# Entries and tails of two attention stages reordered, and FP4 products rounded with one VectorE pass fewer

## The chip, the cores and the metric

One Trainium2 chip, all 8 cores. Each core runs the same program on one batch row (512 tokens of 128 features); the weights go to every core and the cores never talk to each other. The time is that of the slowest core, in device microseconds, the median of the runs. Engines: PE is TensorE, DVE is VectorE, ACT is ScalarE, POOL is GpSimd, SP issues DMAs.

## The reference, cut to what matters

Six residual sublayers follow each other, each ahead of a layer norm: a relu MLP, an attention with 16 heads (64 wide, keys and values from a latent of 32), the MLP again, a gated FFN in FP4, an attention with 16 heads of 8, and the same FP4 FFN again.

```python
x = x + 0.5 * _L0_ffn_ref(_layernorm(x), W1, b1, W2, b2)                 # stage 0
x = x + _L0_attn_ref(_layernorm(x), Wq, Wkv_down, Wk_up, Wv_up, Wout)    # stage 1, "latent"
x = x + 0.5 * _L0_ffn_ref(_layernorm(x), W1, b1, W2, b2)                 # stage 2
x = x + 0.5 * _L1_ffn_ref(_layernorm(x), w_gate, w_up, w_down)           # stage 3, FP4
x = x + _L1_attn_ref(_layernorm(x), W_attn, W_proj)                      # stage 4, with decay
x = x + 0.5 * _L1_ffn_ref(_layernorm(x), w_gate, w_up, w_down)           # stage 5, FP4

def fp4_quant_dequant(x):        # blocks of 16
    scale = max(|block|) / 6.0 (at least 1e-12)
    idx = searchsorted([0.25, 0.75, 1.25, 1.75, 2.5, 3.5, 5.0], |x / scale|)
    return [0, 0.5, 1, 1.5, 2, 3, 4, 6][idx] * sign(x) * scale

h = silu(fp4_linear(x, w_gate)) * fp4_linear(x, w_up)   # 352 wide
return fp4_linear(h, w_down)    # both operands of each product go through fp4_quant_dequant
```

The attention of stage 4 multiplies the softmax by a fixed decay matrix before the values. Both attentions are causal.

## The kernel before, in words

Everything stays in SBUF. The 512 tokens are 4 tiles of 128, treated as two halves of two tiles each. Each engine runs its own list of instructions in a fixed order, written out by hand; semaphores tie the lists together, and nothing is planned at run time.

**Attention** (`att_tensor`, `att_scalar`, `att_vector`, `att_gpsimd`, `att_sync`, `att_sync_all`). The 16 heads are 4 groups of 4. A group has 10 units of scores, 5 for each pair of heads, so there are 40 units (`ALL_UNITS`). At step n PE computes the scores of unit n into bank n % 5 (`natural`, lines L457 and L466, the second adds the mask). DVE takes maxima of finished units in three reductions for each 5 units (`top`, L731, L734/L735, L737), ACT exponentiates with row sums (`exps`, L625). Five steps later PE transposes the unit's probabilities (`turn_unit`, L485), into two banks used in turn, and either ACT (L635) or DVE (L748 in stage 1, L750 with the decay in stage 4) copies them out; what ACT copied in stage 4 POOL multiplies by the decay (L845). Once per group PE multiplies with the values (`values`, L513), DVE takes the reciprocals of the sums (`inverse`, L756), ACT widens them (`widen`, L645), PE turns them (`spread`, L523), ACT copies (`copy_spread`, L652) and DVE normalises (L769). `att_output` (L607) is the output product. The last units are followed by these steps of the last group alone, at steps given by `inverse_at` and `LAST_STEP`: the tail.

**The entry.** Scores need each query and key split in a rounded high part and a low rest, stacked on 96 partitions as high, low, high (or high, high, low). Before the first unit, PE makes the projections (L528 in stage 1, L532 in stage 4), ACT copies the high part (L659, L663), DVE subtracts for the low part (L777, L782), and SP sends three DMAs for each operand which put the parts on their partitions (`stack` in stage 1, L869 and L873; `kst` and `qpair` in stage 4, L890 and L893). In stage 4 the keys are then masked head by head by ACT (two heads of group 0, L669) and POOL (all others, L834). Idle products of the identity (`warm`, L188) stand on PE in some places, 3 of them ahead of the first unit in stage 1 and 14 in stage 4 (`WARM["rows"]`).

**FP4** (`fp4_quantise`). For x (128 wide) and for the product h (352 wide) of each half, two tiles at a time, DVE runs: block maxima (L986), scale (L990), reciprocal (L994), x / scale (L997), exponent bits by a mask (L1003), the exponent kept at 1 or over and multiplied by 1.5 * 2^22 (L1008), add it (L1012), subtract it (L1015), multiply by the scale (L1018). Each step waits for the step before it by a count of `s.dq`. The order on DVE in stages 3 and 5 is: quantise x of half 1, product (L1036) and quantisation of half 0, the same of half 1, residuals. ACT takes the two silus of each half (L964) and copies the turned product (L972, L973).

## Time and profile before

| what | value |
|---|---|
| median of 3 runs | 235.07 us (234.48 to 235.34) |
| the profiled execution | 234.92 us |
| its slowest core (core 0), first to last instruction | 233.2 us |
| the other cores | 227.7 to 232.6 us |
| mean granted PE clock, core 0 | 0.947 |
| mean granted PE clock, cores 1 and 7 | 0.978 |
| stretch of stage 1 on core 0, first projection to the last output product | 24.6 to 96.4 us |
| stretch of stage 4 on core 0, likewise | 137.7 to 201.3 us |
| DVE's maximum of the first unit of a pair (L731, 128x512), mean | 683 ns |
| product quantisation of stages 3 and 5 on DVE | 116.4 to 130.0, 212.7 to 226.2 us |

A page of the profile gives for each engine the busy time, the granted clock of PE in 40 slices, and the chain of work that ended last. A timeline has for each merged entry its start, its length, the engine, line and operation, and in brackets how long the engine was idle before and what released it. Where several instructions are merged (x2), the length is that of all of them with the last one's latency.

### The profile page before, as it was taken

How to read it: one execution, taken by the hardware profiler on the slowest of the kernel's cores; microseconds unless marked ns; L12 is line 12 of the kernel's file. 1: busy time of each engine (PE TensorE's matmuls, PEld its weight loads, DVE VectorE, ACT ScalarE, POOL GpSimd, SP SyncE). 2: the span in 40 equal slices, each digit the busy share in tenths (PEclk: the TensorE clock that was granted, in tenths of full speed). 3: DMA queues.
4: the chain of work that ended last, by engine and by line, in shares of the span. 5: the costliest groups of instructions: out<-in, count | busy, mean ns of one | idle time of the engine just before them, and what ended most of it. 6: DMA issues, size and time to landing. Idle time of an engine off the chain costs nothing.

```text
span 233.2 us, 4657 instructions; the slowest of 8 cores (227.7 to 233.2 us)
## 1 busy us (share of the span) xinstructions
PE 193.1 (83%) x1757; PEld 154.0 (66%) x1757; DVE 158.6 (68%) x410; ACT 120.8 (52%) x380; POOL 47.3 (20%) x65
## 2 busy tenths in 40 slices
PE   0797879987799887979997788888888897897955
PEld 0587366766587666769776667676666675875844
DVE  2216867977869781528899632688695957489980
ACT  2242337994987962148221424689696966312201
POOL 4505056000000000121100112595423222110000
PEclk9999797999999999999999799689999999999985
DMA  4652099994000000000000004500000000000001
GB/s 100 173 127 73 22 165 130 131 127 142 3 3 0 3 1 0 3 3 1 0 0 0 3 0 122 149 3 1 3 1 3 0 3 0 3 0 3 1 0 45
DMA packets 8598, 9.02 MB, mean 39 GB/s; under 512 B 1728, under 2 KB 5888, under 8 KB 8576
## 3 DMA queue, kind: packets, MB, share of 16 engines
q1 hardware_dynamic: 7088, 7.41, 17.2%
q10 hardware_dynamic: 1488, 1.31, 1.9%
q8 instruction: 14, 0.23, 0.4%
q14 instruction: 8, 0.07, 0.1%
HBM read 3.74 MB, written 0.26 MB: 17 GB/s over the span
## 4 chain that ended last, share of the span: by engine, by line
PE 46%; DVE 25%; ACT 14%; issue 6%; DMA 4%; POOL 2%; SPq 2%; POOLq 0%; ACTq 0%; DVEq 0%
PE banks L485 13%; ACT probs L625 8%; PE banks L513 8%; PE banks L457 6%; PE banks L264 4%; PE banks L954 2%; DVE nrm L226 2%; PE banks L466 2%; ACT arena L635 2%; POOL rstd L219 2%; DVE arena L986 2%; PE banks L528 2%; DVE arena L1015 2%; DVE arena L1012 2%; DVE arena L997 2%
## 5 line engine op out<-in xcount | busy, mean ns | idle before, releaser
L625 ACT ACTIVATE probs<-banks,nmax 128x256 f32<-128x256 f32 (+3 forms) x128 | 65.8, 534 | 7.1 <-DVE nmax L731 4.8
L485 PE MATMUL banks<-ident,probs 128*128 128x128 f32 x304 | 49.8, 286 | 11.3 <-ACT probs L625 9.4
L485 PEld LDWEIGHTS banks<-ident,probs 128*128 128x128 f32 x304 | 34.7, 146 | 16.9 <-ACT probs L625 13.7
L219 POOL TENSOR_TENSOR rstd<-ve,half_neg 128x2 f32<-128x2 f32 x12 | 8.3, 698 | 116.7 <-DVE ve L212 116.7
L188 PE MATMUL banks<-ident 128*128 128x128 f32 x250 | 30.0, 275 | 0.0
L188 PEld LDWEIGHTS banks<-ident 128*128 128x128 f32 x250 | 29.2, 192 | 1.0 <-issue 0.2
L625 ACT ACTIVATION_READ_ACCUMULATOR probs<-banks,nmax 128x1 f32 x128 | 27.4, 214 | 0.0
L635 ACT ACTIVATE arena<-banks 128x512 f32<-128x512 f32 x24 | 14.3, 597 | 19.4 <-PE banks L485 18.9
L734 DVE TENSOR_REDUCE nmax<-banks 128x2 f32<-128x768 f32 x16 | 15.3, 954 | 11.8 <-PE banks L466 11.6
L457 PE MATMUL banks<-stack,qpair 96*128 96x128 f32 (+2 forms) x64 | 21.1, 400 | 2.3 <-ACT probs L625 1.3
L457 PE MATMUL banks<-kst,stack 96*128 96x128 f32 (+2 forms) x64 | 21.3, 399 | 1.4 <-DMA stack<-qpair 1.3
L737 DVE TENSOR_REDUCE nmax<-banks 128x2 f32<-128x1024 f32 x16 | 19.4, 1215 | 4.3 <-PE banks L466 4.3
L466 PE MATMUL banks<-mask,ident_b 128*128 128x256 bf16 (+1 forms) x80 | 21.9, 274 | 0.0
L748 DVE COPY arena<-banks 128x512 f32<-128x512 f32 x27 | 18.2, 678 | 4.5 <-PE banks L485 4.3
L248 ACT ACTIVATE nT<-banks 128x256 f32<-128x256 f32 x12 | 4.7, 388 | 28.7 <-PE banks L242 28.6
L750 DVE TENSOR_TENSOR arena<-banks,decay 128x512 f32<-128x512 f32 (+1 forms) x29 | 17.5, 605 | 1.9 <-PE banks L485 1.6
L845 POOL TENSOR_TENSOR arena<-arena,decay 128x512 f32<-128x512 f32 x11 | 13.9, 1271 | 23.1 <-ACT arena L635 23.1
L731 DVE TENSOR_REDUCE nmax<-banks 128x2 f32<-128x512 f32 x16 | 10.9, 683 | 7.2 <-PE banks L466 7.2
L226 DVE TENSOR_SCALAR nrm<-x,mv,rstd 128x128 f32<-128x128 f32 x24 | 8.5, 456 | 8.6 <-POOL rstd L219 8.6
L466 PEld LDWEIGHTS banks<-mask,ident_b 128*128 128x128 bf16 x80 | 8.1, 101 | 9.4 <-issue 5.4
L457 PEld LDWEIGHTS banks<-stack,qpair 96*128 96x128 f32 x64 | 11.1, 206 | 4.5 <-ACT probs L625 2.1
L457 PEld LDWEIGHTS banks<-kst,stack 96*128 96x128 f32 x64 | 10.8, 197 | 4.5 <-issue 2.2
(130 smaller groups left out, 311.1 us busy)
## 6 DMA issues: line engine op xcount, KB each, us to landing
stack<-qpair SPq DMA_DIRECT2D x9, 256.0 KB, 6.9
stack<-qpair SPq DMA_DIRECT2D x6, 128.0 KB, 3.4
decay<-in_decay SPq DMA_DIRECT2D x1, 640.0 KB
kst<-split SPq DMA_DIRECT2D x3, 192.0 KB, 3.4
qpair<-split SPq DMA_DIRECT2D x3, 192.0 KB, 3.7
w<-in_L_ffn_W SPq DMA_DIRECT2D x2, 256.0 KB, 5.0
probs<-in_L_attn_Wq ACTq DMA_DIRECT2D x1, 512.0 KB, 4.5
probs<-in_L_attn_Wout ACTq DMA_DIRECT2D x2, 256.0 KB, 4.7
```

Source lines behind the costliest of these rows:

```text
L188: pe.matmul(k.bank[bank][:, 0:P], k.ident[:, :], k.ident[:, :], start=True, stop=True)
L457: pe.matmul(out[:, c:c + w], queries(g, j, i), keys(g, j, w), start=(h, i, c) == pieces[0], stop=False)
L466: pe.matmul(diagonal, k.ident_b[:, :], mask, start=False, stop=True).then_inc(s.nat, 1)
L485: last = pe.transpose(out[:, n * P:(n + 1) * P], k.probs[:, g % 2, 2 * (pair % 2) + h, b * P:(b + 1) * P], k.ident[:, :])
L513: last = pe.matmul(out[h * 32:(h + 1) * 32, i * P:(i + 1) * P], val, k.turned[:, g % 2, h, c:c + P], start=first, stop=final)
L625: last = act.activation(k.probs[:, g % 2, head, at:at + w], src[:, c:c + w], ACT.Exp, bias=k.nmax[:, g % 2, i, head:head + 1], accum_out=k ...
L635: act.activation(turn_places(k.turned[:, g % 2], pair % 2, v, latent), turn_source(k.bank[TURNS[m % 2]], v, latent), ACT.Copy).then_inc(s. ...
L734: dve.tensor_reduce(own[:, 2, :], k.banks[:, 1:3, P:4 * P], AX, ALU.max, negate=True)
L737: last = dve.tensor_reduce(own[:, 3, :], k.banks[:, 3:5, :], AX, ALU.max, negate=True)
L748: dve.tensor_copy(out, src).then_inc(s.by_dve, 1)
L750: dve.tensor_tensor(out, src, decay_places(k, v), ALU.mult).then_inc(s.by_dve, 1)
L845: pool.tensor_tensor(own, own, decay_places(k, v), ALU.mult).then_inc(s.dc, 1)
```

## The change

- **Entries.** The first operands no longer go through DMA. Weights repeated three times (`wq_first`, `w_first`, filled by ACT) let one product with 96 output rows lay the parts on their partitions; ACT copies all 96 rows, DVE subtracts on the low 32. In stage 1 this is done for heads 0 and 1, in stage 4 for group 0. The full projections come after these on PE, ACT and DVE. The DMAs of what was made this way go away; those of the other heads and groups stay, behind the full projections. In stage 4 ACT's key masking stands ahead of its copies of the full projections. The idle products of `WARM["rows"]` are 0 in both stages.
- **Stage 1, moved work.** The output weights (PE, ACT) and two passes on the FP4 weights (DVE, L1358 and L1361) go into the loop; the buffers of the former move from `probs` to the second half of `arena`; POOL's memset of `v5` goes behind its rounding of the weights.
- **Tails.** For units 36 to 39 `exps(n)` stands ahead of ACT's copies; the last maximum is two reductions of 512 instead of one of 1024; unit 39 is turned into bank 4; `inverse` of the last group stands one step earlier; in stage 1 ACT widens before its copy of unit 37, and the second half of the output product of groups 0 to 2 goes behind `spread`; in stage 4 unit 37 is copied by ACT and multiplied by POOL.
- **FP4 product.** ACT makes `low`, a copy of x / scale times 2^-22. DVE turns the exponent bits into 1.5 * 2^e in one pass, and then runs three scalar_tensor_tensor instructions where L1008, L1012, L1015 and L1018 stood. x itself is quantised as before.

The diff, cut to its core:

```diff
-            norm=12, natural=1, relu=8, rows=(14, 3))
+            norm=12, natural=1, relu=8, rows=(0, 0))
+LAST_TOPS = (1, 2, 2, 3, 4)
+TAIL = ALL_UNITS - 4
+def turn_bank(m):
+    return 4 if m == ALL_UNITS - 1 else TURNS[m % 2]
 def inverse_at(g):
     if g == NG - 1:
-        return LAST_STEP - 2
+        return LAST_STEP - 3
@@ turned_by_act
-    return m % UNITS in (1, 3, 7) and m < ALL_UNITS - 4
+    return m % UNITS in (1, 3, 7)
@@ att_tensor
         if u == 0:
-            if latent:
-                pe.wait_ge(s.qst[g % 2], 48 * (g // 2 + 1))
...
+            if g == 0:
+                pe.wait_ge(s.first_l, 2)
+                pe.wait_ge(s.kl if latent else s.kz, 1)
+    def first_rows(w, bank):
+        pe.matmul(k.bank[bank][0:ROWS, :], w.rearrange("p a c -> p (a c)"), k.nT[:, :],
+                  start=True, stop=True).then_inc(s.first, 1)
     if latent:
         pe.wait_ge(k.ld_rest, 16 * 3)
-        project(0, PROJECT_BANKS[latent][0])
+        first_rows(k.wq_first[:, 0, :, :], FIRST_BANKS[0])
         latent_rows()
-        project(1, PROJECT_BANKS[latent][1])
-        output_weights()
+        first_rows(k.wq_first[:, 1, :, :], FIRST_BANKS[1])
+        for g in range(2):
+            project(g, PROJECT_BANKS[latent][g])
     else:
+        for i in range(2):
+            first_rows(k.w_first[:, i, :, :], FIRST_BANKS[i])
-        if latent and n == 1:
+        if latent and n == 2:
+            pe.wait_ge(s.ql, 1)
+            output_weights()
+        if latent and n == 3:
             all_values()
-        if latent and n in (LAST_STEP - 4, LAST_STEP - 3):
-            att_output(pe, k, s, latent, n - LAST_STEP + 4, range(NG - 1))
+        if latent and n == LAST_STEP - 4:
+            att_output(pe, k, s, latent, 0, range(NG - 1))
+    if latent:
+        spread(NG)
+        att_output(pe, k, s, latent, 1, range(NG - 1))
+        values(NG - 1, 0)
@@ att_scalar
+    def first_rows(i, own):
+        act.wait_ge(s.first, i + 1)
+        act.activation(own, k.bank[FIRST_BANKS[i]][0:ROWS, :], ACT.Copy).then_inc(s.first_h, 1)
     else:
+        first_rows(0, k.kst[0:ROWS, 0, :])
+        first_rows(1, k.qpair[0:ROWS, 0, :])
+        act.wait_ge(k.row_masks, 1)
+        mask_keys()
         project_all(0, s.pk, s.kh, PROJECT_BANKS[latent][0])
         project_all(2, s.q, s.qh, PROJECT_BANKS[latent][1])
         all_values()
     for n in range(-2, LAST_STEP):
+        if TAIL <= n < ALL_UNITS:
+            exps(n)
+        if latent and n == ALL_UNITS:
+            widen(NG - 1)
@@ att_vector
+    def last_top(n):
+        h = n - (ALL_UNITS - 2)
+        dve.wait_ge(s.nat, n + 1)
+        last = dve.tensor_reduce(k.nmax[:, (NG - 1) % 2, T - 1, G - 2 + h:G - 1 + h], k.bank[3 + h], AX, ALU.max,
+                                 negate=True)
+        last.then_inc(s.mx, 1)
+    def first_rows(i, lo):
+        dve.wait_ge(s.first_h, i + 1)
+        rows = slice(LD, 2 * LD) if latent or i else slice(2 * LD, ROWS)
+        dve.tensor_tensor(lo[rows], k.bank[FIRST_BANKS[i]][rows, :], lo[rows].bitcast(F32),
+                          ALU.subtract).then_inc(s.first_l, 1)
+        if latent and n in (PAIR_UNITS, UNITS):
+            weights(2 + n // PAIR_UNITS)
@@ FP4
+DOWN = 2.0 ** -22
+def fp4_lower(act, k, s, a):
+    for n in range(HT):
+        own = slice(n * FI // BLK, (n + 1) * FI // BLK)
+        act.wait_ge(s.dq, STEPS[unit_h(a)] + 7 + n)
+        act.activation(k.hquant[a].low[:, own, :], blocks(k.h[:, a, :, :])[:, own, :], ACT.Copy, scale=DOWN)\
+           .then_inc(s.low, 1)
@@ fp4_gate, between the silus of half 1
+        if a == 1 and n == 0:
+            fp4_lower(act, k, s, 0)
@@ fp4_quantise, for the product
+            dve.tensor_scalar(q.mg[:, i, :].bitcast(U32), xn[:, i, :].bitcast(U32), 0x7F800000, 0x00400000,
+                              ALU.bitwise_and, ALU.bitwise_or).then_inc(s.dq, 1)
+            dve.wait_ge(s.low, HT * (unit - unit_h(0)) + h + 1)
+            dve.scalar_tensor_tensor(xn[:, i, :], q.mg[:, i, :], 1.5, q.low[:, i, :], ALU.max, ALU.add)\
+            dve.scalar_tensor_tensor(xn[:, i, :], q.mg[:, i, :], 1.5, xn[:, i, :], ALU.max, ALU.subtract)\
+            dve.scalar_tensor_tensor(out[:, i, :], xn[:, i, :], -1.0 / DOWN,
+                                     q.scale[:, i].unsqueeze(2).to_broadcast([P, nb, BLK]), ALU.mult, ALU.mult)\
@@ gated, ACT
-                for h in HALVES:
-                    fp4_copy_product(act, k, s, h)
+                fp4_copy_product(act, k, s, 0)
+                fp4_lower(act, k, s, 1)
+                fp4_copy_product(act, k, s, 1)
```

## Rows read from the trace of the kernel before

**Rows 1.** Page, busy us, share and instructions of each engine.

```profile
PE 193.1 (83%) x1757; PEld 154.0 (66%) x1757; DVE 158.6 (68%) x410; ACT 120.8 (52%) x380; POOL 47.3 (20%) x65
```

**Rows 2.** Chain that ended last, first product quantisation of stage 3: start, us, what.

```profile
120.14 0.51 DVE arena L1008 x2
120.64 0.87 DVE arena L1012 x2
```

**Rows 3.** Groups by shape: names, shapes, count | busy us, mean ns | idle, releaser.

```profile
L1008 DVE TENSOR_SCALAR arena<-arena 128x352 f32<-128x352 f32 x8 | 2.4, 336 | 0.0
L1012 DVE TENSOR_TENSOR arena<-arena 128x352 f32<-128x352 f32 x8 | 3.8, 519 | 0.0
L1012 DVE TENSOR_TENSOR arena<-arena 128x128 f32<-128x128 f32 x8 | 1.9, 284 | 0.0
L822 DVE TENSOR_TENSOR x<-banks,x 128x256 f32<-128x256 f32 x4 | 1.7, 421 | 0.6 <-PE banks L607 0.5
L1045 DVE SCALAR_TENSOR_TENSOR x<-banks,x 128x256 f32<-128x256 f32 x4 | 1.7, 420 | 5.0 <-PE banks L954 5.0
```

**Rows 4.** Timeline of stage 3: start, us, engine, line, operation [idle before, releaser].

```profile
118.70 0.93 DVE L997 TENSOR_TENSOR arena<-arena 128x352 f32<-128x352 f32 x2
119.17 0.46 ACT L964 ACTIVATE arena<-banks 128x352 f32<-128x352 f32 x1 [1.60 <-PE banks L931]
```

**Rows 5.** Timeline, entry of stage 4.

```profile
138.63 1.02 PE L532 MATMUL banks<-nT,wq 128*128 128x512 f32 x2
138.83 0.60 ACT L663 ACTIVATE split<-banks 128x512 fp32r<-128x512 f32 x1 [1.28 <-PE banks L532]
139.48 1.05 PE L542 MATMUL banks<-wv,nT 128*128 128x128 f32 x8
142.78 1.34 ACT L669 ACTIVATE stack<-kst,hmask 96x512 fp32r<-96x512 f32 x2 [1.42 <-DMA kst<-split]
144.65 0.50 PE L457 MATMUL banks<-stack,qpair 96*128 96x256 f32 x2 [0.99 <-DMA qpair<-split]
146.04 0.47 ACT L625 ACTIVATE probs<-banks,nmax 128x256 f32<-128x256 f32 x1 [1.93 <-DVE nmax L731]
```

**Rows 6.** Timeline, entry of stage 1.

```profile
27.83 1.02 PE L528 MATMUL banks<-nT,wqk 128*128 128x512 f32 x2
29.52 0.69 DVE L777 TENSOR_TENSOR qpair<-banks,qpair 128x512 fp32r<-128x512 f32 x1 [0.17 <-ACT qpair L659]
30.13 0.73 DVE L1358 TENSOR_SCALAR wmg<-wn 128x1120 uint32<-128x1120 uint32 x1
31.99 0.50 PE L457 MATMUL banks<-kst,stack 96*128 96x256 f32 x2 [1.26 <-DMA stack<-qpair]
33.38 0.47 ACT L625 ACTIVATE probs<-banks,nmax 128x256 f32<-128x256 f32 x1 [2.85 <-DVE nmax L731]
35.69 0.37 ACT L625 ACTIVATE probs<-banks,nmax 128x128 f32<-128x128 f32 x1 [1.13 <-DVE nmax L735]
```

**Rows 7.** Timeline, tail of stage 1.

```profile
83.62 0.69 DVE L748 COPY arena<-banks 128x512 f32<-128x512 f32 x1 [0.16 <-PE banks L485]
84.22 1.21 DVE L737 TENSOR_REDUCE nmax<-banks 128x2 f32<-128x1024 f32 x1
85.93 0.66 PE L485 MATMUL banks<-ident,probs 128*128 128x128 f32 x4 [0.85 <-ACT probs L625]
92.72 0.65 PE L523 MATMUL banks<-ident,rspread 128*128 128x128 f32 x4 [1.20 <-ACT rspread L645]
```

**Rows 8.** Timeline, tail of stage 4.

```profile
193.29 0.66 PE L485 MATMUL banks<-ident,probs 128*128 128x128 f32 x4 [1.06 <-ACT probs L625]
198.04 1.52 PE L513 MATMUL banks<-arena,v 128*32 128x128 f32 x48
```

**Rows 9.** PE in 2 us windows: window, length, busy (count), granted clock, DMA share, GB/s.

```profile
148.00:150.00 2.00, 1.61 (x8) 0.50 0.62 148
```

**Rows 10.** Timeline, end of stage 5: the second half's product is turned.

```profile
225.94 1.51 PE L944 MATMUL banks<-ident,arena 128*128 128x128 f32 x6 [2.71 <-DVE arena L1018]
```

More of the change, by code:

```diff
@@ L114, in __init__ @@
         self.out = sem(f"l{i}_out")
+        self.first = sem(f"l{i}_first")
+        self.first_h = sem(f"l{i}_first_h")
+        self.first_l = sem(f"l{i}_first_l")
         self.qst = [sem(f"l{i}_qst{j}") for j in range(2)] if i == 1 else None
@@ L470, in turn_unit @@
         g = pair // 2
-        out = k.bank[TURNS[m % 2]]
+        out = k.bank[turn_bank(m)]
         pe.wait_ge(s.ex, needs_scores(m) + 1)
@@ L556, in att_tensor @@
         all_values()
-    warm(pe, k, 2, WARM["rows"][latent])
+    warm(pe, k, 0, WARM["rows"][latent])
     for n in range(LAST_STEP):
@@ L578, in att_tensor @@
                     values(g, a)
-        if latent and n in (LAST_STEP - 4, LAST_STEP - 3):
-            att_output(pe, k, s, latent, n - LAST_STEP + 4, range(NG - 1))
-        if n == LAST_STEP - 2:
+        if latent and n == LAST_STEP - 4:
+            att_output(pe, k, s, latent, 0, range(NG - 1))
+        if not latent and n == LAST_STEP - 2:
             values(NG - 1, 0)
-    spread(NG)
+    if latent:
+        spread(NG)
+        att_output(pe, k, s, latent, 1, range(NG - 1))
+        values(NG - 1, 0)
+    else:
+        spread(NG)
     values(NG - 1, 1)
@@ L635, in copy_turned @@
         act.activation(turn_places(k.turned[:, g % 2], pair % 2, v, latent),
-                       turn_source(k.bank[TURNS[m % 2]], v, latent), ACT.Copy).then_inc(s.by_act, 1)
+                       turn_source(k.bank[turn_bank(m)], v, latent), ACT.Copy).then_inc(s.by_act, 1)
     def widen(g):
@@ L714, in att_scalar @@
                 copy_spread(g + 1)
-        if 0 <= n < ALL_UNITS:
+        if 0 <= n < TAIL:
             exps(n)
         if latent and n == 0:
+            before_values()
+        if latent and n == 1:
             all_values()
-    widen(NG - 1)
+    if not latent:
+        widen(NG - 1)
     copy_spread(NG if latent else 1)
@@ L772, in project @@
         dve.wait_ge(s.qh, g + 1)
-        wait(dve, s.qst[g % 2], 48 * (g // 2))
         if g == 2:
             dve.wait_ge(s.qst_second, 48)
+        if g == 3:
+            dve.wait_ge(s.qst[1], 48)
         c = 2 * (g % 2)
@@ L792, in att_vector @@
             weights(step)
-        project(0, PROJECT_BANKS[latent][0])
+        first_rows(0, k.stack[:, 0, :])
         latent_rows()
-        project(1, PROJECT_BANKS[latent][1])
-        for step in range(3, 5):
-            weights(step)
-    else:
+        first_rows(1, k.stack[:, 1, :])
+        for g in range(2):
+            project(g, PROJECT_BANKS[latent][g])
+    else:
+        first_rows(0, k.kst[:, 0, :])
+        first_rows(1, k.qpair[:, 0, :])
         project_all(0, s.kh, s.kl, PROJECT_BANKS[latent][0])
@@ L981, in fp4_quantise @@
     tiles = tuple(enumerate((slice(0, nb), slice(nb, 2 * nb))))
-    n = STEPS * unit
+    n = STEPS[unit]
+    product = unit >= unit_h(0)
     for h, i in tiles:
@@ L1140, in build @@
         k.hquant = [quant_buffers(2 * FI), quant_buffers(2 * FI)]
+        for q in k.hquant:
+            q.low = low
         k.xquant = [quant_buffers(HT * D), quant_buffers(HT * D)]
@@ L1280, in score_weights @@
                 scores = k.bank[SCORE_BANKS[odd]][:, 0:H // 2 * LD].rearrange("p (g n c) -> p g n c", g=NG, n=G // 2)
+                act.activation(k.wq_first[:, odd, :, :], scores[:, 0, 0, :].unsqueeze(1).to_broadcast([P, 3, LD]),
+                               ACT.Copy, scale=float(HD) ** -0.5)
                 act.activation(k.wqk[:, 0, :].rearrange("p (n c o) -> p o n c", o=2, n=G // 2)[:, odd],
@@ L1297, in output_weights @@
                 act.wait_ge(pe_w, 3)
-                act.activation(k.wvo[:, :, :].rearrange("p g d -> p (g d)"), k.bank[3][:, :], ACT.Copy)\
+                act.activation(k.wvo[:, :, :].rearrange("p g d -> p (g d)"), k.bank[VALUES][:, :], ACT.Copy)\
                    .then_inc(act_w, 1)
@@ L1312, in _ @@
                            k.bank[4][:, 0:(FT - 1) * P], ACT.Copy).then_inc(act_w, 1)
-            for w, c, scale in ((k.wq5, 0, float(HD2) ** -0.5), (k.wk5, D, 1.0)):
+            for i, (w, c, scale) in enumerate(((k.wk5, D, 1.0), (k.wq5, 0, float(HD2) ** -0.5))):
+                act.activation(k.w_first[:, i, :, :], wattn[:, c:c + LD].unsqueeze(1).to_broadcast([P, 3, LD]),
+                               ACT.Copy, scale=scale)
                 act.activation(w[:, 0:LD], wattn[:, c:c + LD], ACT.Copy, scale=scale)
@@ L1435, in output_weights @@
                     j, g = h % G, h // G
-                    last = pe.matmul(k.bank[3][j * LD:(j + 1) * LD, g * D:(g + 1) * D],
+                    last = pe.matmul(k.bank[VALUES][j * LD:(j + 1) * LD, g * D:(g + 1) * D],
                                      wvT[rows, h // 2, :], wout[rows, h // 2, :], start=True, stop=True)
```

108 lines of the change are left out of this document (63 added, 45 removed).

## The prediction

> **What bounds the kernel now.** I read the page first. PE is busy 83% of the span, DVE 68%, ACT 52% [rows 1], yet no engine is the bound throughout; the six stages follow each other strictly, so I took the chain of waits next and went stage by stage. In the two FP4 stages the chain is DVE alone, from the first product of half 0 to the last rounding of half 1: the two tiles of each step follow each other without a gap, 0.51 us for a tensor_scalar step of two tiles, 0.87 us for a step with two tensors [rows 2]. The same pattern stands four times in the trace (two halves, stages 3 and 5). In the attentions the chain changes engine every half microsecond among PE, ACT and DVE; there only the start (the entry) and the end (the tail) have waits that one can name. So I price these in the timeline: the DMA ahead of the first scores, and the idle times of PE in the tails. The sum is made on the profiled execution, whose slowest core has 233.2 us of span and 1.72 us around it, 234.92 in all; that is 0.15 below the median of 235.07.
>
> **FP4 products.** DVE loses one instruction per tile. What stood as mask, max-and-multiply, add, subtract, multiply (five) becomes mask-and-or, and three scalar_tensor_tensor (four). The mask with a second operation added stays a tensor_scalar; the one removed is also a tensor_scalar, 336 ns by itself [rows 3] and 0.51 us for two on the chain [rows 2]. The other three change from tensor_tensor to scalar_tensor_tensor with both tensors f32 in SBUF. The trace has no such instruction. The nearest pair reads one operand from PSUM: 420 ns as scalar_tensor_tensor, 421 ns as tensor_tensor, same shape [rows 3]. So I take no difference. From below: nothing speaks for less than a tensor_tensor. From above: half the rate. A tensor_tensor costs (519 - 284) / (352 - 128) = 1.05 ns per column [rows 3], so half the rate adds 0.37 us to each of 24 instructions, 8.9 us.
>
> The Trainium skill (Vector Engine (DVE) Microarchitecture Reference, section "Points that are easy to get wrong") states that the scalar_tensor_tensor shape with two non-bf16 SBUF sources halves throughput, as both read ports are consumed. By it the sum would be the rival "half rate" below; no row here shows this combination, and the pair of rows with a PSUM source neither bears it out nor excludes it.
>
> DVE also gains a wait, on ACT's lowered copy. ACT's copy of 128x352 should take what its silu of that shape takes, 0.46 us [rows 4]. For half 1 ACT is idle. For half 0 the copy stands behind the first silu of half 1, which starts at 119.17 and ends at 119.63, while x / scale of the first tile is ready at about 119.2 [rows 4]. So the two copies end at about 120.1 and 120.55, and DVE wants them where L1008 starts now, 120.14, and a quarter microsecond or more later [rows 2]: at most 0.05 to 0.1 us late. Behind these copies stands the second silu, which DVE needs only at its next product, three microseconds later. Gain per stage: 2 x 0.51 - 0.07 = 0.95, for two stages **1.9 us**. PE's turning of half 0 stays behind its idle products and starts late, but DVE doesn't wait for it; its cover is the whole quantisation of half 1.
>
> **Entry of stage 4.** Now the scores start at 144.65, released by DMA, and the first exponential at 146.04 [rows 5]. After: a projection takes 0.85 us on PE (138.63 to 139.48, [rows 5]). Two first products, two full ones and the values fill PE from 137.8 to 142.1. ACT copies at 138.83 and 139.68, 0.60 each, then masks for 1.34 to 141.6, and only then copies the full projections, to 142.8. DVE follows with its second subtraction to about 143.6, and the first maximum is queued behind it: this is a wait that replaces part of the DMA's. The maximum takes 0.7 (683 ns in the table), so the first exponential starts at 144.4. Gain **1.6 us**, not the 2.5 that the scores gain (144.65 to 142.1). The DMAs of groups 1 to 3 start three microseconds before the place they have now ends, so what POOL masks from them comes no later. The 14 idle products had filled the wait for DMA; real products fill it now.
>
> **Entry of stage 1.** The third projection ends at about 28.9 [rows 6]. Its ACT copy and DVE subtraction end at 30.2, as they do now for group 1 [rows 6]; PE meanwhile makes two full projections, to about 30.7. So scores start 1.3 us before 31.99. But again two copies and two subtractions of 0.69 [rows 6] stand ahead of the first maximum, so the exponentials start at about 32.75 instead of 33.38, and the second ones, now held by values and clock to 35.69, about a microsecond earlier. On a core whose PE clock is still at the lower level all five products pass at half speed and the gain goes to nothing. I take 0.8. Against it: two passes on FP4 weights move from DVE's idle time into the loop, where DVE is nearly full (0.73 us [rows 6] each; cost 0 to 1.5, I take 0.3, as PE and ACT also wait for each other there). Net **0.5 us**.
>
> **Tail of stage 1.** PE waits 0.85 for exponentials of late units at 85.93 and 1.20 for the widened sums at 92.72 [rows 7]. Both are addressed, 2.05 in all. Not all of it comes: DVE's first half maximum now stands ahead of a normalisation of 0.69 and a copy of 0.69 [rows 7] that frees a bank for PE, and two reductions of 512 cost about 0.15 more than the one of 1.21 [rows 7]. The second wait should go whole, as sums are now inverted a step earlier and 1.34 us of output product stand behind the spread; of the first hardly anything, and a third of a microsecond is lost to the later copies. **0.9 us**, bounds 0 and 2.05.
>
> **Tail of stage 4.** PE waits 1.06 at 193.29 for the exponentials of unit 36 [rows 8], which ACT ran behind a copy. That goes. Unit 37's extra pass on POOL should end before PE needs it for the last values, which now start at 198.04 [rows 8] and then at about 197.1. **0.9 us**, bounds 0 and 1.06 plus the shorter waits behind it, say 1.5.
>
> **Sum.** 1.9 + 1.6 + 0.5 + 0.9 + 0.9 = 5.8 us. 235.07 - 5.8 = 229.3; I say **229.2**. The granted clock is kept as it is. PE falls to the lower of its two levels (1.2 of 2.4 GHz) for some microseconds in the opening of stage 4 (granted 0.50 [rows 9]) and at the end of stages 3 and 5, after 2.71 us without work [rows 10]; that gap shrinks by a microsecond.
>
> **Rivals.**
> - *Half rate.* Each scalar_tensor_tensor pays 0.37 us more: 24 of them, all on the chain, 8.9 us. 229.2 + 8.9 = 238.1. It decides for slower from 5.8 / 24 = 0.24 us each. For it: both sources f32 in SBUF, a form the trace has not. Against it: the equal pair [rows 3] and that tensor_tensor reads the same two tensors at 1.05 ns per column. Chance 0.08.
> - *The entries give nothing.* The loops take the head start back, as the first units are not what limits a loop in which three engines hand over to each other, or a clock at the lower level eats it. Then 229.2 + 2.1 = 231.3. For it: maxima are queued behind the new subtractions, idle products are gone. Chance 0.17.
> - *The clock stays up.* Shorter gaps spare the fall of the clock in the opening of stage 4 and at the end of stages 3 and 5. The last turn takes 1.51 us at the lower level [rows 10], and at the other about a third less; with the output products behind it and four turns in stage 4 that is 1 us a place, 3 in all: 226.2. For it: the faster cores have such stretches less often already (mean granted clock 0.978 on cores 1 and 7, 0.947 on core 0). Against it: a gap of 1.7 us stays. Chance 0.15.
> - *The change does less than it says*: ACT's copies come late and DVE waits for them in each half, which eats the 1.9, and the tails give half: 229.2 + 1.9 + 0.9 = 232.0. Chance 0.05.
>
> The forecast has 0.55. All but half rate are faster by over 0.5%, about 1.2 us, which a measurement of this kernel can tell from no change. Range: the forecast's own is 227.5 to 231, the clock's case and the lost entries widen it to 225.5 to 232.5, which leaves half rate out. Some of each rival may come at once; I give 0.88 for faster, 0.04 for the same, 0.08 for slower.
>
> **What would show it.** In the changed trace, the three scalar_tensor_tensor steps should last 0.87 us for two tiles, with at most 0.1 us of idle DVE before the first; a pair of 1.6 us is half rate. First exponentials should start 1.6 us earlier after the layer norm in stage 4, about 0.6 in stage 1, with DVE's maximum just behind its second subtraction. PE should pass from the last turn to the spread without a wait in stage 1. Wrong would be: entries that begin earlier but loops that end as late as now, a third long stretch at granted 0.50, or POOL's multiplication of unit 37 as the releaser of the last values.

## The result and the profile after

The changed kernel takes 227.9 us in the median (four runs, 225.4 to 235.5) against 235.2 for the kernel before; the ratio is 0.960, 95% interval 0.950 to 0.970. A repeat of the same kernel, beside seven runs of the kernel before, gave 225.75 (225.4 to 226.3) against 234.54, ratio 0.962 (0.959 to 0.965). In some executions of either kernel two or more cores are granted a lower clock for tens of microseconds (two of those first four, 229.4 and 235.5, are such), so every ratio here is formed from the other executions, and the profile shown is that of the repeat. The change gives 9.0 us (234.54 x 0.0383), where I had forecast 5.8. Both medians lie in the stated range of 225.5 to 232.5, 1.3 and 3.5 us below 229.2; the repeat lies below the 227.5 to 231 that I had given the forecast itself.

Its page, to be read against [rows 1]: busy time, share of the span and instructions of each engine, then the granted clock in 40 slices.

```profile
span 224.0 us, 4619 instructions; the slowest of 8 cores (220.2 to 224.0 us)
PE 187.5 (84%) x1731; PEld 148.7 (66%) x1731; DVE 157.3 (70%) x407; ACT 127.3 (57%) x397; POOL 48.8 (22%) x66
PEclk9999699999699999999999999799999999999995
```

The busy sums say little. DVE is busy 1.3 us less and ACT 6.5 us more, yet the span is 9.2 us shorter. The time went out of waits, so I read by landmarks: starts of instructions in the timeline that exist in both kernels, as the difference between two such starts, median over the eight cores.

| stretch | before | changed | gain |
|---|---|---|---|
| stage 1, second half's rstd to first exponential (entry) | 12.6 | 10.5 | 2.1 |
| stage 1, first to last exponential (loop) | 52.3 | 53.0 | -0.6 |
| stage 1, last exponential to stage 2's rstd | 10.8 | 9.5 | 1.3 |
| stage 3, second rstd to stage 4's first rstd (FP4) | 19.35 | 18.41 | 0.94 |
| stage 4, first to second rstd | 3.8 | 3.3 | 0.5 |
| stage 4, second rstd to first exponential (entry) | 10.9 | 8.7 | 2.2 |
| stage 4, first to last exponential (loop) | 47.9 | 46.7 | 1.1 |
| stage 5, its second rstd to the end (FP4 and output) | 21.5 | 20.6 | 0.9 |

The rows sum to 8.5; the rest is the step from the median core to the slowest. The 0.5 between stage 4's two rstds is not the change's: in both kernels this stretch takes 2.75 us on every core whose PE clock is not at the lower level there, and 3.3 to 4.3 on the others, which are six of eight before, four in the repeat and seven in the changed kernel's first profile. A finer reading takes the start of a unit's first exponential. In stage 1 before and after, unit 15 starts 31.2 and 29.9 us behind the second rstd, unit 20 at 39.9 and 39.1, unit 39 at 64.9 and 63.4. The head start of 2.1 has shrunk to 0.8 by unit 20, and the 1.5 at unit 39 has the tail's first part in it. These are medians over cores of two kinds, which the section on the loop takes apart.

### The profile page after: what moved, and what is told of

Same layout as the page of the kernel before. It is cut to its first block, busy times and chain, and to the rows that moved or that the text cites. A ratio compares the mean times of both kernels' runs of the same rounds, so it can differ in the third digit from the quotient of the medians.

```text
span 227.6 us, 4619 instructions; the slowest of 8 cores (221.8 to 227.6 us)
## 1 busy us (share of the span) xinstructions
PE 195.7 (86%) x1731; PEld 155.7 (68%) x1731; DVE 157.1 (69%) x407; ACT 127.4 (56%) x397; POOL 48.6 (21%) x66
## 4 chain that ended last, share of the span: by engine, by line
PE 52%; DVE 23%; ACT 14%; issue 5%; DMA 3%; POOL 2%; SPq 0%; ACTq 0%; DVEq 0%
PE banks L496 13%; PE banks L524 9%; ACT probs L655 7%; PE banks L468 6%; PE banks L193 5%; PE banks L269 3%; PE banks L996 2%; PE banks L558 2%; PE banks L636 2%; PE banks L1019 2%; ACT arena L665 2%; POOL rstd L224 2%; PE banks L477 2%; PE banks L279 2%; DVE arena L801 2%
## 5 line engine op out<-in xcount | busy, mean ns | idle before, releaser
L496 PE MATMUL banks<-ident,probs 128*128 128x128 f32 x304 | 51.2, 295 | 11.1 <-ACT probs L655 6.9
L496 PEld LDWEIGHTS banks<-ident,probs 128*128 128x128 f32 x304 | 36.5, 150 | 16.2 <-ACT probs L655 10.6
L193 PEld LDWEIGHTS banks<-ident 128*128 128x128 f32 x216 | 27.5, 207 | 1.0
L193 PE MATMUL banks<-ident 128*128 128x128 f32 x216 | 28.0, 290 | 0.0
L468 PE MATMUL banks<-stack,qpair 96*128 96x128 f32 (+2 forms) x64 | 22.5, 423 | 1.2 <-ACT probs L655 0.9
L914 POOL TENSOR_TENSOR arena<-arena,decay 128x512 f32<-128x512 f32 x12 | 15.2, 1271 | 27.0 <-ACT arena L665 27.0
L468 PE MATMUL banks<-kst,stack 96*128 96x128 f32 (+2 forms) x64 | 20.1, 379 | 0.3
L782 DVE TENSOR_REDUCE nmax<-banks 128x2 f32<-128x1024 f32 x14 | 17.0, 1216 | 4.8 <-PE banks L477 4.8
L996 PE MATMUL banks<-wgu,nT 128*128 128x352 f32 x32 | 11.6, 511 | 1.9 <-ACT nT L253 1.9
L231 DVE TENSOR_SCALAR nrm<-x,mv,rstd 128x128 f32<-128x128 f32 x24 | 7.2, 344 | 8.6 <-POOL rstd L224 8.6
```

The costliest lines, as they stand in the source:

```text
L193: pe.matmul(k.bank[bank][:, 0:P], k.ident[:, :], k.ident[:, :], start=True, stop=True)
L468: pe.matmul(out[:, c:c + w], queries(g, j, i), keys(g, j, w), start=(h, i, c) == pieces[0], stop=False)
L496: last = pe.transpose(out[:, n * P:(n + 1) * P], k.probs[:, g % 2, 2 * (pair % 2) + h, b * P:(b + 1) * P], k.ident[:, :])
L782: last = dve.tensor_reduce(own[:, 3, :], k.banks[:, 3:5, :], AX, ALU.max, negate=True)
L996: last = pe.matmul(k.bank[2 * n + i][:, 0:FI], k.nT[:, t * P:(t + 1) * P], k.wgu[:, i, :], start=True, stop=True)
```

## The experiments

I had these theories before the first: the time comes from (a) FP4, (b) the entries, (c) the tails; the rival was that stage 1's entry gain is due to the clearing of `v5`, which the diff moves out of the entry too and which the prediction never priced; and that stage 1's loop gives its head start back to something outside the change.

**The change, and the clearing put back.** m_after_again is the changed kernel itself. Expected:

> The changed kernel itself, as the base for the three beside it. Both theories expect about 226 us in runs whose two dies agree (9 us under the kernel before). In the entry of stage 1, from the second rstd of its layer norm to the first exponential, 10.5 us; on TensorE a stop of 1.3 to 2.3 us in unit 19's step with no releaser, on every core.

m_memset_back is the changed kernel with one edit:

```diff
+            pool.memset(k.v5[:, :, :, :], 0.0)
...
-            pool.memset(k.v5[:, :, :, :], 0.0).then_inc(by_pool, 1)
```

> The changed kernel with only the memset of v5 put back where it stood, on GpSimd right behind the layer norm's rstd of stage 1. Theory A (the memset holds up VectorE's normalisation, 1.87 us instead of 0.60): the entry of stage 1 grows by 1.25 us, from 10.5 to 11.75, and the kernel by 0.5 to 1.3 us. Rival B (the entry gained all 2.2 us from the new first products, and the clock): the entry stays at 10.5 and the time is the same within 0.3 us.

Measured: 227.5 us, ratio 0.968 (0.964 to 0.972), 1.75 us more than the changed kernel beside it. Stage 1's entry is 12.7 again in the median, the value of before (12.6), and not 11.75 as expected. So with the clearing in place, the two early first products and the moved passes give the median core's entry nothing. The clock has a part in this: on six cores the granted clock is 0.50 for 6.8 us in that entry, and on cores 1 and 5, where it is so for 3.4 us, the entry is 11.56. What the clearing does is seen in the timeline of core 0 of the kernel before (start, length, engine, line, operation, idle before and releaser):

```profile
20.99 0.69 POOL L219 TENSOR_TENSOR rstd<-ve,half_neg 128x2 f32<-128x2 f32 x1 [2.06 <-DVE ve L212]
21.63 1.80 POOL L1237 MEMSET v<- 128x2048 f32 x1
21.72 1.86 DVE L226 TENSOR_SCALAR nrm<-x,mv,rstd 128x128 f32<-128x128 f32 x2 [0.81 <-POOL rstd L219]
23.63 0.44 PE L242 MATMUL banks<-ident,nrm 128*128 128x128 f32 x2 [1.54 <-DVE nrm L226]
```

and of core 4 of the changed kernel's repeat:

```profile
21.60 0.23 POOL L1341 TENSOR_SCALAR_AFFINE_SELECT hm<-hm 128x16 f32<-128x16 f32 x1
21.68 0.60 DVE L231 TENSOR_SCALAR nrm<-x,mv,rstd 128x128 f32<-128x128 f32 x2 [0.81 <-POOL rstd L224]
22.34 0.44 PE L247 MATMUL banks<-ident,nrm 128*128 128x128 f32 x2 [0.27 <-DVE nrm L231]
```

The same two tensor_scalar take 1.86 us beside the clearing and 0.60 without it, and PE waits 1.54 us instead of 0.27. The DVE row starts 0.09 us after the POOL row and ends 0.15 us after it: this reads as DVE held, not slowed, and it is the same on all eight cores. The Trainium skill (SBUF — State Buffer, section "Who interferes with whom") says that GpSimd and a DVE operation in its two-port mode take one shared pair of ports, whoever issues first for the whole instruction, while the other blocks. These rows agree, with 1.26 us as the price of one 1.80 us instruction; that this tensor_scalar runs in the two-port mode is not shown by itself.

**That edit alone on the kernel before** (p_memset_only):

```diff
-            pool.memset(k.v5[:, :, :, :], 0.0)
...
+            pool.memset(k.v5[:, :, :, :], 0.0).then_inc(by_pool, 1)
```

> The kernel before with the memset of v5 moved behind the rounding of the weights, nothing else. Theory A (it holds up VectorE's normalisation): entry of stage 1 from 12.6 to 11.35 us, 1.25 us faster in all. Rival B (the normalisation is not what the entry waits for, or the loop takes it back): entry at 12.6, or the same time.

Measured: 232.35, ratio 0.992 (0.989 to 0.996). The entry falls from 12.6 to 11.1. Granted 0.50, which lasts 6.8 us in that entry on seven of eight cores before, lasts 3.4 on all eight (three of them have another 3.4 us right behind the first exponential). Core 0 of the kernel before has 3.4 us there too, and its entry is 12.39: at the same clock the clearing is worth 1.26 (12.39 to 11.13), just what the rows above show, and the other 0.25 goes with the clock. So of the entry's 2.1 us in the median, 1.5 come from the clearing alone, none from the rest (early products, passes moved) alone, and 2.1 from both together.

**The loop of stage 1.** PE stops in it once. In the changed kernel's first profile this shows on core 1, timeline:

```profile
52.15 0.69 DVE L801 COPY arena<-banks 128x512 f32<-128x512 f32 x1 [0.16 <-PE banks L496]
53.88 0.60 PE L496 MATMUL banks<-ident,probs 128*128 128x128 f32 x4 [1.45 <-issue]
```

"issue" means that nothing in the profile released it. What else ran just before is in the table of DMA queues for 51.0 to 51.5 us of that core:

```profile
q1 hardware_dynamic: 42, 0.13, 65.8%
q8 instruction: 1, 0.02, 13.1%
```

One block of instructions is fetched (q8) while q1 carries the load of the decay table, 640 KB, which nothing needs before stage 4. The theory: PE stops because its next instructions come late behind that load. Rivals: the idle products removed, the two passes of FP4 weights that now stand in the loop, or the moved clearing. m_decay_late is the changed kernel with the load issued after stage 1:

```diff
-            load(sp, k.decay[:, :], a["decay"], ld_l4)
...
+            sp.wait_ge(S[1].out, 1)
+            load(sp, k.decay[:, :], a["decay"], ld_dec)
...
-            act.wait_ge(ld_l4, 16 * (3 + G))
+            act.wait_ge(ld_l4, 16 * (2 + G))
...
+            act.wait_ge(ld_dec, 16)
```

> The changed kernel with the load of the decay table (640 KB) started only when stage 1's output product is done, under its own semaphore, waited for by ScalarE ahead of stage 4. Theory A (TensorE's next block of instructions is fetched while that load fills the DMA engines, and arrives late): the unexplained stop of 1.3 to 2.3 us near unit 19 goes on all cores, units 16 to 20 take 7.4 us again instead of 9 to 10, and the kernel is 1.5 to 2.5 us faster than the changed one. Rival B (the stop is a semaphore or bank wait, or the fetch is late whatever else runs): stop and time stay, within 0.3 us.

Measured: 223.6 us, ratio 0.951 (0.948 to 0.955), 2.2 us under the changed kernel beside it, and the fastest kernel of this study. Waits of PE on core 4 from 46 to 62 us, changed kernel's repeat (line waited, releaser: us in total, times, longest):

```profile
PE banks L496 <- issue: 1.8, 1, 1.8
PE banks L496 <- ACT probs L655: 1.3, 2, 1.0
```

In m_decay_late the same stop has 0.36 us on that core and at most 0.63 on any:

```profile
53.93 0.60 PE L496 MATMUL banks<-ident,probs 128*128 128x128 f32 x4 [0.36 <-issue]
```

In the repeat six cores show the stop (1.7 to 2.3 us), not all eight as expected. On the other two unit 20 starts at 37.2 behind the rstd, on four of the six at 39.0 to 39.4 (core 0 at 40.9; core 6, late already at unit 0, at 40.5). On core 0, the slowest, PE's clock is at the lower level for 3.4 us behind the stop, from 57.7 us, a stretch that no core of the kernel before has. In the kernel before, three cores start unit 20 at 38.6 and five at 39.8 to 40.4, so it had the stop too, though its trace names it on core 2 alone. Among undisturbed cores the change gains 1.3 at unit 20 and 2.1 at unit 39 (63.6 to 61.5).

Where the fetch falls goes with this. Counted from the second rstd it starts at 26.1, 28.1 and 30.4 us on the three cores of the kernel before that lose nothing and at 33.0 to 33.5 on the other five; at 29.3 on the two cores of the repeat without the stop and at 32.4 to 33.7 on the six with it; at 29.2 to 31.0 in m_decay_late. The fetch itself does not take longer under the load: 1.0 to 1.1 us on the cores with the stop, 1.1 to 1.7 in m_decay_late, and PE goes on 1.2 to 1.5 us behind its end in both. What differs is the start: PE runs out of work 0.2 to 0.7 us after it in the repeat, and 1.8 to 2.0 us after it on the three cores of m_decay_late that still show a rest of the stop. That fits a fetch whose start is held back; what holds it back these rows do not say.

The same edit on the kernel before, p_decay_late:

> The kernel before with the decay table loaded only behind stage 1's output product. The kernel before shows the stop of TensorE, 1.6 us, on some of its cores only (those where the block of instructions is fetched after 50 us). Theory A (fetch against load): those cores lose it, the spread among cores in units 16 to 20 goes, and the slowest core is 0.5 to 1.5 us faster. Rival B: nothing moves.

Measured: 232.2, ratio 0.992 (0.988 to 0.995), so 1.9 us; its loop takes 51.3 against 52.3. The rest lies in stages that the edit leaves as they were, where fewer cores of this trace are at the lower clock: in the opening of stage 4 one core of eight, five before. So the stop is a cost of the kernel before that the change neither made nor removed.

**The two passes on the FP4 weights** (`wmg`, `wn`), put back ahead of the loop in the changed kernel (q_passes_early):

```diff
+        for step in range(3, 5):
+            weights(step)
...
-        if latent and n in (PAIR_UNITS, UNITS):
-            weights(2 + n // PAIR_UNITS)
```

> The changed kernel with VectorE's two passes on the FP4 weights (0.73 us each) back ahead of stage 1's loop. Theory A (they are what the loop lost between units 5 and 10: 6.6 us there instead of 5.8): 5.9 us there, first exponential 1 to 1.5 us later than 10.5, since the passes stand ahead of the first maximum, so in sum no change within 0.7 us. Rival B (the loss is the wait for group 1's DMA at unit 10): 6.6 us stay between units 5 and 10 and the kernel is 1 to 1.5 us slower.

Measured: 228.4 (226.1 to 234.3), ratio 0.966 (0.960 to 0.971), not to be told from the changed kernel's. Its trace tells more: units 5 to 10 take 5.9 us, as before, where the changed kernel takes 6.6. The first exponential comes at 11.95 instead of 10.53. Moving the passes thus saves 1.4 in the entry and costs 0.8 at units 5 to 10; of the lead 0.4 is left at unit 10 and 0.2 at unit 15, and the time by unit 39 is equal (63.3 and 63.4). Early products with the passes still ahead of them are later (11.95) than no early products at all (11.1 in p_memset_only).

**FP4 and the tails, each alone on the kernel before.** p_fp4_only has the new products, ACT's lowered copies and their semaphore:

```diff
+            act.activation(k.hquant[a].low[:, own, :], blocks(k.h[:, a, :, :])[:, own, :], ACT.Copy, scale=DOWN)
...
+            dve.scalar_tensor_tensor(xn[:, i, :], q.mg[:, i, :], 1.5, q.low[:, i, :], ALU.max, ALU.add)\
...
+            dve.scalar_tensor_tensor(xn[:, i, :], q.mg[:, i, :], 1.5, xn[:, i, :], ALU.max, ALU.subtract)\
...
+            dve.scalar_tensor_tensor(out[:, i, :], xn[:, i, :], -1.0 / DOWN,
```

> The kernel before with the FP4 products alone changed. Theory A (one VectorE pass fewer per tile, scalar_tensor_tensor at the rate of tensor_tensor): 1.9 us faster, 0.95 in each of stages 3 and 5, nothing elsewhere. Rival B (part of the whole gain of 9 us is the clock, which the shorter gaps at the end of stages 3 and 5 keep up): 1 to 3 us more than that, with the last turn and output products at full clock.

Measured: 231.6, ratio 0.988 (0.983 to 0.992), so 2.9 us (2.0 to 3.9) where 1.9 was expected. Stage 3 takes 18.41 us, to the hundredth the changed kernel's value. The other microsecond is left open: in this trace four of eight cores end at full clock, two of eight before, which fits rival B, but such stretches change from execution to execution. The products of half 0 on core 4 of the changed kernel's repeat:

```profile
116.04 0.87 ACT L1039 ACTIVATE low<-arena 128x352 f32<-128x352 f32 x2
116.06 0.59 DVE L1081 TENSOR_SCALAR arena<-arena 128x352 uint32<-128x352 uint32 x2
116.63 0.96 DVE L1086 SCALAR_TENSOR_TENSOR arena<-arena,low 128x352 f32<-128x352 f32 x2
117.51 0.95 DVE L1090 SCALAR_TENSOR_TENSOR arena<-arena 128x352 f32<-128x352 f32 x2
118.38 0.95 DVE L1094 SCALAR_TENSOR_TENSOR arena<-arena 128x352 f32<-128x352 f32 x2
```

and the new shape among the groups (busy, mean ns, idle before):

```profile
L1086 DVE SCALAR_TENSOR_TENSOR arena<-arena,low 128x352 f32<-128x352 f32 x8 | 3.8, 519 | 0.0
L1090 DVE SCALAR_TENSOR_TENSOR arena<-arena 128x352 f32<-128x352 f32 x8 | 3.8, 518 | 0.0
```

From start to start a step takes 0.88 and 0.87 us, as on the chain of before [rows 2]; the 0.95 of a row runs to the end of its last write. A single one takes 519 ns, the tensor_tensor's value of [rows 3].

p_tails_only has the order of the last exponentials, the two last maxima of one unit each, the earlier inversion and widening of the sums, and unit 37's pass on POOL:

```diff
+LAST_TOPS = (1, 2, 2, 3, 4)
+TAIL = ALL_UNITS - 4
...
+        if TAIL <= n < ALL_UNITS:
+            exps(n)
...
-        return LAST_STEP - 2
+        return LAST_STEP - 3
...
-    return m % UNITS in (1, 3, 7) and m < ALL_UNITS - 4
+    return m % UNITS in (1, 3, 7)
```

> The kernel before with the tails alone changed (order of the last exponentials, two last maxima, unit 39's bank, the earlier inverse, the output product behind the spread in stage 1, unit 37 on ScalarE and GpSimd in stage 4). By the prediction 0.9 us in stage 1 and 0.9 in stage 4, 1.8 in all. The trace of the changed kernel says 1.3 us from the last exponential to the next layer norm in stage 1 and about 1 us inside the last ten units of stage 4: 2.3 in all.

Measured: 230.65, ratio 0.988 (0.982 to 0.995), so 2.7 us (1.2 to 4.2). In stage 1 units 35 to 39 take 5.1 instead of 5.8 us, and the stretch behind the last exponential 9.5 instead of 10.8: 2.0 us in all. In stage 4 units 35 to 39 take 5.1 instead of 6.0, and behind the last exponential nothing changes (7.75 before, 7.74 changed).

q_tail_exps splits that: of the tails it holds only the order of the exponentials with the two last maxima and unit 39's own bank.

```diff
+def turn_bank(m):
+    return 4 if m == ALL_UNITS - 1 else TURNS[m % 2]
...
-        if 0 <= n < ALL_UNITS:
+        if 0 <= n < TAIL:
```

> The kernel before with half of the tail's edits: exponentials of units 36 to 39 ahead of the copies, the last maximum in two, unit 39 turned into bank 4. The inverse, the widening and the output product stay where they were, and in stage 4 unit 37 stays with VectorE. All tail edits together gave 1.0 us from unit 35 to 39 and 0 behind it in stage 4, and 0.7 plus 1.3 in stage 1. Theory A (the gain in stage 4 is the order of exponentials; in stage 1 most is the work put behind the last sums): 1.0 in stage 4, 0.7 to 0.9 in stage 1, 1.8 in all. Rival B (the earlier inverse and the moved output product carry both): under 0.5 in each stage.

Measured: ratio 0.994 (0.991 to 0.997). In stage 4 units 35 to 39 take 5.1 us here too, so the whole 0.9 of its tail comes from the order of the exponentials, and none from unit 37's pass on POOL or the earlier inversion. Units 35 to 39 of stage 1 take 5.1 us, as with all of the tails, but the stretch behind is 11.2, longer than before's 10.8. So a net 0.3 comes from the order, and the other 1.7 of stage 1's tail from the sums inverted a step earlier and the output products behind the spread. On core 6 of the changed kernel's repeat that tail is:

```profile
83.63 1.06 PE L496 MATMUL banks<-ident,probs 128*128 128x128 f32 x8 [0.87 <-DVE arena L801]
84.53 1.50 PE L636 MATMUL banks<-wvo,yT 128*128 128x128 f32 x12
85.87 1.47 PE L496 MATMUL banks<-ident,probs 128*128 128x128 f32 x12
87.18 0.60 PE L534 MATMUL banks<-ident,rspread 128*128 128x128 f32 x4
87.62 1.50 PE L636 MATMUL banks<-wvo,yT 128*128 128x128 f32 x12
89.05 2.39 PE L524 MATMUL banks<-arena,latn 128*32 128x128 f32 x80
```

The spread follows the last turn with no wait, where 1.20 us stood [rows 7]. In place of the wait of 0.85 for exponentials [rows 7] stands one of 0.87 for DVE's copy of an earlier turn. From 84.53 on no row here has a wait.

**The idle products.** m_warm_back gives the changed kernel the 14 products and 3 rows of idle work again:

```diff
-            norm=12, natural=1, relu=8, rows=(0, 0))
+            norm=12, natural=1, relu=8, rows=(14, 3))
```

> The changed kernel with the idle products ahead of the first unit put back: 3 in stage 1, 14 in stage 4. Theory A (they only fill TensorE's queue, real products do their work now): stage 4's first exponential comes up to 1.5 us later, as 28 passes of 0.06 to 0.12 us stand in front of the first scores, stage 1's is 0.3 us later, and the clock is no better: 1 to 2 us slower in all. Rival B (they keep the clock up in the opening of stage 4): fewer cores have a stretch at granted 0.50 between 138 and 146 us, and the time is the same or less.

Measured: 228.75, ratio 0.974 (0.971 to 0.978), 3 us slower than without. Stage 4's entry on core 4:

```profile
135.48 3.29 PE L193 MATMUL banks<-ident 128*128 128x128 f32 x28
138.53 0.48 PE L468 MATMUL banks<-stack,qpair 96*128 96x256 f32 x2
139.17 0.69 DVE L776 TENSOR_REDUCE nmax<-banks 128x2 f32<-128x512 f32 x1 [2.42 <-PE banks L477]
139.90 0.47 ACT L655 ACTIVATE probs<-banks,nmax 128x256 f32<-128x256 f32 x1 [3.33 <-DVE nmax L776]
```

and the same place in the changed kernel's repeat, core 4:

```profile
135.98 1.02 PE L543 MATMUL banks<-nT,wq 128*128 128x512 f32 x2
136.84 1.05 PE L553 MATMUL banks<-wv,nT 128*128 128x128 f32 x8
137.65 0.48 PE L468 MATMUL banks<-stack,qpair 96*128 96x256 f32 x2
137.72 1.29 DVE L836 TENSOR_TENSOR split<-banks,split 128x512 fp32r<-128x512 f32 x2 [1.09 <-ACT split L694]
138.92 0.68 DVE L776 TENSOR_REDUCE nmax<-banks 128x2 f32<-128x512 f32 x1
139.64 0.47 ACT L655 ACTIVATE probs<-banks,nmax 128x256 f32<-128x256 f32 x1 [0.82 <-DVE nmax L776]
```

With the idle products the maximum waits for PE; without, it stands directly behind DVE's subtraction, as forecast. The entries of stage 4 are 11.4 and 8.7 us. The idle products do keep the clock: no core falls to 0.50 in the opening of stage 4, and its loop takes 45.8 instead of 46.7. They repay one microsecond of nearly three. The rest of the 3 us is in stage 1, where 3 such products stand again and unit 39 starts 0.75 us later.

q_no_idle takes the 14 products away from the kernel before, whose scores still wait for DMA:

```diff
-            norm=12, natural=1, relu=8, rows=(14, 3))
+            norm=12, natural=1, relu=8, rows=(0, 3))
```

> The kernel before with the 14 idle products ahead of stage 4's first unit left out, DMA entry unchanged. Theory A (there they lie inside the wait for the DMA): first exponential of stage 4 at 10.9 us behind the second rstd as before, and the same time within 0.5 us. Rival B (they hold the clock): TensorE does nothing from 140.3 to 144.6, the clock falls for the opening of stage 4 on all eight cores, and the kernel is 1 to 2 us slower.

Measured: ratio 1.005 (1.002 to 1.008). The entry stays (11.1, 10.9 before), and the clock now falls in the opening on all cores: unit 20 starts at 36.4 at the earliest, where three cores had 34.1 to 34.4. Inside a wait the idle products earn 0.5%; in front of real work they cost.

**Both later edits together**, the late load and the early passes on the changed kernel (q_both):

> The changed kernel with the decay table loaded late and the two passes early. If the late load is worth 2.3 us against the changed kernel by itself and the passes are neutral, this is 2.3 us faster than the changed one, about 223.5 us; if the passes cost a microsecond in front of the loop, 224.5.

Measured: 228.0 in the median of six runs, 222.5 the lowest; the scatter is too wide for a ratio. Whether it beats m_decay_late stays open. In its trace stage 1's loop takes 49.8 us (51.3 in m_decay_late), which the entry's later start offsets.

## Why the prediction was right, and where it was off

**FP4: right.** Forecast 0.95 a stage, measured 0.94 in stage 3 and 0.9 in the last stretch, which moves with the clock (its 21.5 became 20.6 in the changed kernel, 20.1 in p_fp4_only, and 20.5 in p_decay_late, which leaves FP4 alone). Its shortest value over the cores, with the clock up, goes from 20.5 to 19.5, so 1.0 there. The Trainium skill (Vector Engine (DVE) Microarchitecture Reference, section "Points that are easy to get wrong") states half throughput for two non-bf16 SBUF sources; worked out from that, my estimate was 1.6 us for each pair. The trace disagrees, 519 ns against the 519 of the tensor_tensor. The 0.07 us of idle DVE charged for ACT's copy is 0.06: the mask step starts at 116.06 and the next at 116.63, 0.57 where two tiles take 0.51.

**Entry of stage 4: mechanism right, size under.** The order of events is the one forecast (copies, then second subtraction, then maximum). The first exponential comes 2.2 us earlier instead of 1.6. Counted from the start of the first products (137.8 in the forecast, 133.36 us on core 4 of the repeat) the scores start at +4.3 in both, the second subtraction ends at +5.8 in the forecast and +5.65 measured, and the exponential starts at +6.6 and +6.28: 0.3 us too dear, half of it in ACT's copies. Another 0.2 is that I worked on core 0, whose entry gained 2.0. No run has this entry alone on the kernel before; that it is these steps is read from the trace. The second gain stands behind the entry and is the clock's, which I had kept as it is. Before, five of eight cores pass the opening at the lower level (1.2 of 2.4 GHz) for 3.4 or 6.8 us, and unit 20 starts at 35.9 to 36.1 there, 34.1 to 34.4 on the other three. Changed, all start it at 32.7 to 32.9. So the gain at unit 20 is 1.5 us on a core with full clock, near the 1.6 forecast, and 3.1 on one without. The windows of core 4 show that a low stretch is still there (busy time and count of PE, PEld, DVE, ACT, POOL; granted clock; DMA share; GB/s):

```profile
140.00:142.00 2.00, 0.72 (x4) 0.49 (x5) 2.00 (x4) 1.82 (x10) 0.00 (x0) 1.00 1.03 260
142.00:144.00 2.00, 2.00 (x13) 1.81 (x13) 1.22 (x2) 1.59 (x7) 1.52 (x4) 0.75 0.88 205
144.00:146.00 2.00, 2.00 (x10) 1.56 (x10) 1.39 (x3) 2.00 (x7) 2.00 (x4) 0.50 0.00 0
```

It follows 2 us in which PE was busy for 0.72, but that is not all that decides: core 6 has the same two microseconds and stays up.

```profile
140.00:142.00 2.00, 0.73 (x4) 0.49 (x5) 2.00 (x4) 1.83 (x10) 0.00 (x0) 1.00 1.02 260
144.00:146.00 2.00, 1.64 (x12) 1.09 (x11) 1.98 (x4) 2.00 (x8) 2.00 (x4) 1.00 0.00 0
```

In the repeat it costs nothing in the end: cores 3 and 6, which have none, are 1.0 us ahead at unit 15 and wait about that long for DVE before unit 20 (row of core 3).

```profile
153.56 0.86 PE L524 MATMUL banks<-arena,v 128*32 128x128 f32 x24 [1.08 <-DVE arena L803]
```

POOL is busy without a pause from 144 to 152 on these cores; whether POOL or DVE sets that pace I have not tested. The change doesn't make it safe either: in q_passes_early, whose stage 4 is the changed kernel's, three cores have 6.8 us at granted 0.50, their entry takes 10.2 and unit 20 starts at 35.4.

**Entry of stage 1: wrong in its working.** I forecast 0.8 less 0.3. At the first exponential it is 2.1. The step that failed is that the moved clearing was not counted at all, and it carries 1.5. What I did work out, the early first products, comes out only where granted 0.50 lasts 3.4 us: there products and moved passes together take the entry from 12.39 (core 0 before) to 11.56 (cores 1 and 5 of m_memset_back), 0.8 as forecast. Where it lasts 6.8 the clause "the gain goes to nothing" came true; that was so on seven of eight cores before and on six of m_memset_back, and should have been the forecast. The passes, charged at 0.3, cost 0.8 in the loop, and I had not seen that the entry needs them gone: with the early products and the passes still ahead it is 11.95, with neither changed 11.1, with both 10.5. On cores without PE's stop 1.3 of the 2.1 is left at units 20 to 35, and in the median over all cores, more of which have the stop, 0.8: near the 0.5 forecast, but by errors that cancel, which is luck.

**Tail of stage 1: mechanism right, size off by half.** Forecast 0.9 within 0 to 2.05, measured 2.0. The second wait went whole, as said. The first stayed, under another releaser. Both terms of the sum were mis-sized. The order of the exponentials I had at minus a third of a microsecond (nothing gained, later copies lost); q_tail_exps shows plus 0.3 (0.7 up to unit 39, 0.4 lost behind it). The earlier inversion and the moved output product I had at the wait of 1.20; they give 1.7. What makes the difference of 0.5 is not shown. One thing in these rows misleads a reader who adds row lengths: a row of four turns is 0.66 long [rows 7], but back to back twelve run from 85.87 to the spread's start at 87.18, 0.44 for four.

**Tail of stage 4: right.** Forecast 0.9, measured 0.9, all of it from the order of the exponentials (q_tail_exps). Unit 37's pass on POOL neither gains nor costs: the stretch behind the last exponential is 7.7 us with and without it.

**Rivals.** "Half rate" fell with 519 ns. "The entries give nothing" holds in part: stage 1's loop took back 1.3 of 2.1 in the median, 0.8 on cores without the stop. "The clock stays up" gives a good part of what exceeds the forecast. Core 0 is the slowest in both traces, and its 9.2 us can be split: 1.5 from stage 1's second rstd to stage 2's first (forecast 1.4), 0.9 in stage 3 (0.95), 1.1 between stage 4's rstds (nothing), 4.0 from there to stage 5's first rstd (2.5), 1.4 in the last stretch (0.95), 0.2 ahead of stage 1. The 1.5 too many in stage 4 are the clock's: the three cores that pass its opening at full clock before gain 2.4 there, as forecast, the other five 4.0. The 1.1 goes with the clock as well, but changes from execution to execution. At the end of stage 5 six of eight cores are at the lower level before (for 4.0 to 7.7 us) and seven in the repeat (4.2 to 5.8), so that place did not clear. On core 0 stage 1 comes out near its forecast only because the clearing and the tail gave what the stop and the low clock behind it took. The time measured, 225.4 to 226.3 in the repeat, is close to that rival's 226.2, but not by its sum of 1 us in each of three places.

## What to carry to other kernels

Price every line that a diff moves, a memset on GpSimd above all: what it costs is not its own 1.8 us but what DVE does beside it (1.86 us instead of 0.60 here). A head start at a loop's entry is worth what is left at the first place where another resource sets the pace, so read it at unit 20, not at the first exponential, and core by core, since a median over two groups of cores hides both. Idle products paid inside a wait (0.5%); once the wait is gone they are a wait.

## What the runs showed of the hardware

PE can stop for 1.3 to 2.4 us with "issue" as the only releaser when the block with its next instructions is fetched while a large load fills the DMA engines. Moving that load (640 KB) past the loop cut the stop to 0.6 us or less and the kernel by 2.2 us, with no change in the loop itself. That the load is the cause rests on this removal in two kernels (2.2 and 1.9 us); that it works through the fetch is argued from the q8 row and from where the fetch starts, not shown by a run of its own.
